# Reordering normalizations, stores and loads between the first expert stage and attention

**Profiler page.** How to read it: one execution, slowest core, us unless ns; L and a number is a source line. 1 busy time by engine, 2 the same in 40 slices (tenths; PEclk the granted TensorE clock), 3 DMA queues, 4 the chain that set the end, 5 groups by cost and what they waited for, 6 DMA issues and landing times.

```text
span 675.2 us, 14132 instructions
## 1 busy us (share of the span) xinstructions
PE 610.9 (90%) x5352; PEld 304.2 (45%) x5352; DVE 539.4 (80%) x1137; ACT 386.8 (57%) x767; POOL 188.6 (28%) x310
## 2 busy tenths in 40 slices
PE   1999995969589999999999999999999978868996
PEld 1964442643234444444444444444444334753442
DVE  6658894769568999999999999999999545455775
ACT  1400223760057888898889888888888965220000
POOL 4103582890012322222222222222312212110111
PEclk9979996985559999999999999999999998557999
DMA  8100000233310111121111111111110232200111
GB/s 261 63 0 0 1 0 0 95 110 124 141 49 12 50 55 33 35 57 50 31 40 58 42 31 49 58 36 31 54 54 9 66 81 64 73 0 0 48 31 47
DMA packets 31748, 34.40 MB, mean 51 GB/s; under 512 B 9920, under 2 KB 19904, under 8 KB 31680
## 3 DMA queue, kind: packets, MB, share of 16 engines
q1 hardware_dynamic: 31680, 33.50, 16.5%
HBM read 22.11 MB, written 10.75 MB: 49 GB/s over the span
## 4 chain that ended last, share of the span: by engine, by line
PE 79%; DVE 6%; SPq 5%; DMA 3%; issue 3%; ACT 2%; POOL 1%; POOLq 0%; DVEq 0%; ACTq 0%
PE banks L1205 23%; PE banks L1187 17%; PE banks L1093 17%; PE banks L1173 9%; PE banks L1050 3%; SPq L387 3%; PE banks L1169 2%; PE banks L1042 2%; SPq L399 2%; PE banks L1216 1%; DMA parts_dram<-parts 1%; PE banks L1122 1%; PE banks L1072 1%; PE banks L1156 1%; DVE prob L949 1%
## 5 line engine op out<-in xcount | busy, mean ns | idle before, releaser
L962 DVE TENSOR_REDUCE pmax<-banks 128x1 f32<-128x512 f32 (+2 forms) x576 | 350.3, 680 | 27.3 <-PE banks L1173 26.9
L750 ACT ACTIVATE prob<-banks 128x512 f32<-128x512 f32 x576 | 312.2, 606 | 71.4 <-PE banks L1187 64.9
L1187 PE MATMUL banks<-stack_q,stack_k 50*128 50x512 bf16 (+3 forms) x768 | 192.1, 334 | 9.6 <-DMA stack_q<-m_parts 9.4
L1173 PE MATMUL banks<-stack_k,stack_q 48*128 48x128 bf16 (+2 forms) x1280 | 198.0, 276 | 0.4 <-DVE pmax L962 0.4
L1205 PE MATMUL banks<-prob,v_st 128*32 128x256 f32 (+2 forms) x2304 | 186.9, 397 | 0.5 <-POOL prob L624 0.5
L624 POOL TENSOR_SCALAR_AFFINE_SELECT prob<-prob 128x512 f32<-128x512 f32 x128 | 79.3, 638 | 227.3 <-ACT prob L750 227.3
L1187 PEld LDWEIGHTS banks<-stack_q,stack_k 50*128 50x128 bf16 x768 | 57.0, 95 | 141.6 <-ACT prob L750 109.2
L1093 PE MATMUL banks<-ews,xnt_all 128*128 128x512 f32 x256 | 114.1, 608 | 1.1 <-DVE ews L859 1.1
L1173 PEld LDWEIGHTS banks<-stack_k,stack_q 48*128 48x128 bf16 x1280 | 88.8, 98 | 22.1 <-DVE pmax L962 12.7
L1093 PEld LDWEIGHTS banks<-ews,xnt_all 128*128 128x128 f32 x256 | 50.0, 196 | 63.7 <-issue 62.3
L1205 PEld LDWEIGHTS banks<-prob,v_st 128*32 128x32 f32 x2304 | 45.9, 108 | 54.0 <-issue 40.6
(11 more groups left out here) (99 smaller groups left out, 402.0 us busy)
## 6 DMA issues: line engine op xcount, KB each, us to landing
parts_dram<-parts SPq DMA_DIRECT2D x18, 256.0 KB
stack_q<-parts_dram SPq DMA_DIRECT2D x32, 96.0 KB
stack_k<-parts_dram SPq DMA_DIRECT2D x32, 96.0 KB
x_sb<-x SPq DMA_DIRECT2D x4, 512.0 KB, 6.5
stack_q<-parts_dram SPq DMA_DIRECT2D x32, 64.0 KB
stack_k<-parts_dram SPq DMA_DIRECT2D x32, 64.0 KB
y_dram<-y_sb SPq DMA_DIRECT2D x64, 32.0 KB
y_sb<-y_dram SPq DMA_DIRECT2D x8, 256.0 KB, 2.9
```

The lines of the kernel that those rows point to most:

```text
L750: nc.scalar.activation(prob[:, s % N_PBUF, :], st_ps[index % N_RING][:], ACT.Exp, scale=SCALE).then_inc(exp_done, 1)
L962: ins = nc.vector.tensor_reduce(pmax[:, j, qt:pieces[-1][0] + 1:step, c:c + 1], work[w][:].rearrange("p (a t) -> p a t", t=tiles * P), AX. ...
L1173: ins = nc.tensor.matmul(work[w][:, col:col + tiles * P], stack_q[r][rows, j // 2, qt * P:(qt + 1) * P], stack_k[r][rows, j // 2, k0 * P:( ...
L1187: ins = nc.tensor.matmul(st_ps[index % N_RING][:, col:col + w], stack_k[r][rows, j // 2, kt * P:(kt + 1) * P], stack_q[r][rows, j // 2, q: ...
```

**Timings so far.**

- measured, median of 3: 677.17 us
- the profiled execution's own time: 676.99 us
- its span: 675.2 us
- PE busy: 610.9 us (90%)
- DVE busy: 539.4 us (80%)
- ACT busy: 386.8 us (57%)
- POOL busy: 188.6 us (28%)
- mean granted TensorE clock: 0.91

**Task.**

```python
def ffn(x):                       # E = 8 experts, TOP_K = 2
    gate = einsum('bsd,ed->bse', x, gate_w) + gate_b
    _, idx = top_k(gate, 2)
    counts = zeros(E).at[idx.reshape(-1)].add(1.0)
    expert_out = relu(einsum('bsd,ehd->bseh', x, expert_w) + expert_b)
    return einsum('bseh,e->bsh', expert_out, counts) / idx.size

def attention(x):                 # H = 16, L = 64, DH = 8, DHE = 4
    q_lat, k_lat, v_lat = (x @ Wq_down, x @ Wk_down, x @ Wv_down)      # (b, t, H, L)
    q = concat(q_lat @ Wq_up_c, rope(q_lat @ Wq_up_e))
    k = concat(k_lat @ Wk_up_c, rope(k_lat @ Wk_up_e))
    v = v_lat @ Wv_up
    att = softmax(causal(q @ k.T / sqrt(DH)))
    return (att @ v) @ Wc

x = x + 0.5 * ffn(layernorm(x))
x = x + attention(layernorm(x))
x = x + 0.5 * ffn(layernorm(x))
```

**Modification.** ScalarE normalizes six chunks before the loop over chunks, and the last two inside its first two passes. The product for the value weights moves from ahead of the experts into the second chunk of the first expert stage. The parts in DRAM and the columns of the query and key weights are laid out so that the two heads of a half lie side by side in a row: one row of a stack is 4 KB in one piece instead of two pieces of 2 KB. The keys' parts are stored from the last to the first, so that the parts in each run of products follow each other in DRAM for queries and for keys, and no part is read several times by a broadcast. A store of parts is four DMAs instead of six. The SyncE queue loads the stacks of groups 0 and 1 one after the other, then stores batches 1 and 2, loads the first half of the first maxima, stores batch 3 and loads the second half; the wait for all batches' parts ahead of the maxima is gone, and a wait stands at the first load of each batch instead. The rotation tables are loaded by head.

```diff
-PRODUCTS = [(0, 0), (0, 1), (0, 2), (1, 0), (1, 1), (2, 0)]
+RUNS = [[(0, 2), (1, 1), (2, 0)], [(0, 1), (1, 0)], [(0, 0)]]
+PRODUCTS = [ab for run in RUNS for ab in run]
...
-STACK_PARTS = [(half, first, side, [ab[side] for ab in PRODUCTS[first:first + n]])
-               for first, n in ((0, 3), (3, 2), (5, 1)) for half in range(2) for side in range(2)]
+STACK_PARTS = [(half, PRODUCTS.index(run[0]), side, (0, 2 - run[0][1])[side], len(run))
+               for run in RUNS for half in range(2) for side in range(2)]
...
-        parts = [sb(f"parts{p}", [P, 2, 3, T], BF16) for p in range(N_PARTS)]
+        parts = [sb(f"parts{p}", [P, 3, 2, T], BF16) for p in range(N_PARTS)]
...
-        parts_dram = nc.dram_tensor("parts_dram", [3, B, 2 * G, 2, DHE * HG, T], BF16, kind="Internal").ap()
+        parts_dram = nc.dram_tensor("parts_dram", [B, 2, 3, 2, L, T], BF16, kind="Internal").ap()
...
             for table, src in ((cos_sb, cos), (sin_sb, sin)):
-                for side in range(2):
-                    sp.dma_start(table[side * L:(side + 1) * L, :], src.rearrange(
-                        "(g h f) t -> g h f t", g=G, h=2)[:, 1, :, :]).then_inc(w_loaded, 16)
+                for j in range(HG // 2):
+                    sp.dma_start(table[j:P:HG // 2, :], src.rearrange(
+                        "(g h d j) t -> g h d j t", g=G, h=2, d=DHE)[0:1, 1, :, j, :].broadcast_to(
+                            [P // DH, DHE, T])).then_inc(w_loaded, 16)
...
                 sp.wait_ge(lo_ready, 2 * (2 * it + last + 1))
                 cols = slice(first * CH, (last + 1) * CH)
-                for s in range(2):
-                    for c in range(3):
-                        sp.dma_start(parts_dram[c, it, :, s, :, cols], parts[it % N_PARTS][:, s, c, cols]).then_inc(
-                            parts_written[it], 16)
+                src = parts[it % N_PARTS]
+                sp.dma_start(parts_dram[it, 0, :, :, :, cols].rearrange("c s p t -> p (c s) t"),
+                             src[0:L, :, :, cols].rearrange("p c s t -> p (c s) t")).then_inc(parts_written[it], 16)
+                for c in range(3):
+                    sp.dma_start(parts_dram[it, 1, 2 - c, :, :, cols].rearrange("s p t -> p s t"),
+                                 src[L:P, c, :, cols]).then_inc(parts_written[it], 16)
 
             def load_stack_part(n, r, k):
-                half, first, side, of = STACK_PARTS[k]
+                half, first, side, c, count = STACK_PARTS[k]
                 stack = (stack_q[r], stack_k[r])[side]
-                src = parts_dram[of[0]:of[-1] + 1, n // G, side * G + n % G, :, :, :].rearrange(
-                    "c h (d j) t -> c (h d) j t", j=HG)[:, :, half:HG:2, :]
-                if of[0] == of[-1]:
-                    src = src.broadcast_to([len(of), DH, HG // 2, T])
+                p = (n % G * 2 + half) * DH
                 row = half * HALF_ROWS + first * DH
-                sp.dma_start(stack[row:row + len(of) * DH, :, :], src).then_inc(stack_loaded[r], 16)
+                sp.dma_start(stack[row:row + count * DH, :, :],
+                             parts_dram[n // G, side, c:c + count, :, p:p + DH, :].rearrange(
+                                 "c s (d j) t -> (c s) d (j t)", j=HG // 2)).then_inc(stack_loaded[r], 16)
 
             def load_stacks(n, r):
+                if n % G == 0:
+                    sp.wait_ge(parts_written[n // G], 2 * 64 if n == 0 else 64)
                 for k in range(N_STACK_DMA):
                     load_stack_part(n, r, k)
...
             for p in range(2):
                 store_parts(0, p, p)
-            sp.wait_ge(parts_written[0], 2 * 96)
-            load_stacks(0, 0)
-            for b in range(1, B):
+            for n in range(2):
+                load_stacks(n, n)
+            for b in range(1, B - 1):
                 store_parts(b, 0, 1)
-                if b == 1:
-                    load_stacks(1, 1)
-            for b in range(1, B):
-                sp.wait_ge(parts_written[b], 96)
-            for h in range(2):
-                load_maxima(0, 0, h)
+            load_maxima(0, 0, 0)
+            store_parts(B - 1, 0, 1)
+            load_maxima(0, 0, 1)
             group(0, 0, first=True)
...
-            for n in range(2 * PAIRS):
+            chunks = 2 * PAIRS
+            for n in range(chunks - 2):
                 normalize(n)
             copy_transposed(1, 0, 0)
-            chunks = 2 * PAIRS
             for n in range(chunks):
                 if n + 1 < chunks:
                     copy_transposed(1, (n + 1) // 2, (n + 1) % 2)
                 split_first(n, 0)
                 if n > 0:
                     for s in range(2):
                         split_second(n - 1, s)
+                if n < 2:
+                    normalize(chunks - 2 + n)
                 copy_values(n)
                 split_first(n, 1)
...
             def experts(f):
                 pe.wait_ge(cnt_ready[f], 1)
                 nc.tensor.matmul(st_ps[0][:, 0:E], ones[:], counts[:], start=True, stop=True).then_inc(cnt_sum[f], 1)
-                if f == 0:
-                    weight_product("v")
...
                             if f == 0 and s == 1:
-                                pe.wait_ge(w_ready, 2)
+                                pe.wait_ge(w_ready, 1)
                         else:
                             pe.wait_ge(exp_used[f][s], 4 * c)
+                        if f == 0 and c == 1 and s == 1:
+                            weight_product("v")
                         for t in range(TPC):
+                            if f == 0 and c == 1 and s == 1 and t == TPC - 1:
+                                pe.wait_ge(w_ready, 2)
```

More of the change, by code:

```diff
@@ L200, in build @@
         v_ps = bank[6:8]
-        w_prod_ps = {"q": bank[7][:, 0:CH // 2], "k": bank[7][:, CH // 2:CH], "v": bank[6][:, 0:C]}
+        w_prod_ps = {"q": bank[7][:, 0:CH // 2], "k": bank[7][:, CH // 2:CH], "v": bank[7][:, 0:C]}
         x_sb = sb("x_sb", [P, N_TILE, C])
@@ L219, in build @@
         up = {n: sb(f"up_{n}", [P, 2, 2, DH]) for n in "qkv"}
-        w_qk = sb("w_qk", [P, 3, 2, G, DHE, HG])
+        w_qk = sb("w_qk", [P, 3, 2, G, 2, DHE, HG // 2])
         w_v = sb("w_v", [P, C])
@@ L584, in split @@
                 atleast(pool, lo_ready, 2 * n - 2)
-                nc.gpsimd.tensor_tensor(rest[p][1], rot_a[p], parts[n // 2 % N_PARTS][:, 1, 0, chunk_cols[p]],
+                nc.gpsimd.tensor_tensor(rest[p][1], rot_a[p], parts[n // 2 % N_PARTS][:, 0, 1, chunk_cols[p]],
                                         ALU.subtract).then_inc(rest_ready[1], 1)
@@ L591, in split_last @@
                     whole = parts[n // 2 % N_PARTS]
-                    nc.gpsimd.tensor_tensor(whole[:, s, 2, chunk_cols[p]], rest[p][s], whole[:, s, 1, chunk_cols[p]],
+                    nc.gpsimd.tensor_tensor(whole[:, 2, s, chunk_cols[p]], rest[p][s], whole[:, 1, s, chunk_cols[p]],
                                             ALU.subtract).then_inc(lo_ready, 1)
@@ L688, in split_first @@
                     if n // 2 >= N_PARTS:
-                        act.wait_ge(parts_written[n // 2 - N_PARTS], 2 * 96)
+                        act.wait_ge(parts_written[n // 2 - N_PARTS], 2 * 64)
                 else:
                     act.wait_ge(rot_sum, n + 1)
-                nc.scalar.copy(parts[n // 2 % N_PARTS][:, s, 0, chunk_cols[p]], rot_a[p] if s else qk_ps[0]).then_inc(hi_ready[s], 1)
+                nc.scalar.copy(parts[n // 2 % N_PARTS][:, 0, s, chunk_cols[p]], rot_a[p] if s else qk_ps[0]).then_inc(hi_ready[s], 1)
             def split_second(n, s):
@@ L696, in split_second @@
                 act.wait_ge(rest_ready[s], n + 1)
-                nc.scalar.copy(parts[n // 2 % N_PARTS][:, s, 1, chunk_cols[p]], rest[p][s]).then_inc(mid_ready[s], 1)
+                nc.scalar.copy(parts[n // 2 % N_PARTS][:, 1, s, chunk_cols[p]], rest[p][s]).then_inc(mid_ready[s], 1)
             act.wait_ge(consts, 10)
@@ L706, in _ @@
                     for m in range(2):
-                        ins = nc.scalar.copy(w_qk[:, kind, side, :, :, 2 * m:2 * m + 2],
-                                             src[:, :, m, r, :, d:d + DHE].rearrange("p g i d -> p g d i"))
+                        ins = nc.scalar.copy(w_qk[:, kind, side, :, :, :, m], src[:, :, m, r, :, d:d + DHE])
             ins.then_inc(w_ready, 1)
@@ L1121, in products @@
                         pe.wait_ge(exp_used[0][1], 4 * 2 * PAIRS)
-                    nc.tensor.matmul(qk_ps[i], w_qk[:, i, :, :, :, :].rearrange("p s g d j -> p (s g d j)"),
+                    nc.tensor.matmul(qk_ps[i], w_qk[:, i, :, :, :, :, :].rearrange("p s g h d j -> p (s g h d j)"),
                                      xnt[p][:], start=True, stop=True).then_inc(qk_ready[i], 1)
```

**Estimate beforehand.** The prediction took three waits of TensorE between the first expert stage and the first attention scores as the cost; gains of 7 + 2 + 9 = 18 us gave 659.5 us, range 652 to 667.

**Effect.** Change in run time: -3.0%.

The kernel after the change takes 657.62 us (median of four executions, 654.19 to 657.97), against 677.2 us for the kernel before; the ratio is 0.9698 (95% interval 0.9657 to 0.9739), or about 20 us less. The profiled execution took 657.87 us, with a span of 656.1 us.

What follows compares the result with a forecast made beforehand.

Steps and rivals of the forecast that it cites:

- the term for the SyncE queue: Before the first group's maxima: TensorE's 9.4 us wait goes nearly whole, as they no longer wait for batches 1 to 3; 9 us.
- Seven us from ScalarE's two normalizations in the loop: Before the first query and key products: TensorE goes on near 103 us, rotation starts about 107.5, loop ends some 7 us earlier.
- Two us from the wait of 4.6 us for the first stacks: Before the first stacks: stores come with the chunks, eight instead of twelve, so most of TensorE's 4.6 us idle shrinks; 2 us.
- Nothing later eats the gain up: After the first scores: the attention groups keep their work, so the 18 us gained before them stays.
- The strongest way to the other side: TensorE's clock stays at the lower level some 45 us longer, losing about 21 us, giving 680 us; slower had chance 0.03.

**Why the prediction was right, and where its reason was wrong.**

The change makes the kernel faster, 657.62 us against 677.2, and the main cause is two waits of TensorE in front of attention, removed by two parts of the change that are worth about as much each. One is ScalarE's order: with all eight normalizations put back ahead of the chunk loop the kernel took 662.21 us, at 0.9817 of the time before instead of 0.9698, and TensorE again waited 8.4 us for its first transposed chunk. The other is the shape in which the parts are written to DRAM: the kernel before with only that shape changed, a store going to 16 blocks of rows instead of 8, took 665.0 us (ratio 0.9858), and the kernel with the new orders gained the same from it (0.9868 without, 0.9719 with). The change's own layout, whose stores have 64 rows outermost, gave as much by itself (666.36 us, 0.9876). The new order of the SyncE queue adds little: put back to the old one, the kernel took 656.28 us (ratio 0.9702), the same within the intervals. Only with ScalarE's old order was it seen to be worth something: the new layout with both old orders took 666.36 us, and with the new order of the queue (and the value weights' product moved) 662.21 us, by the ratios some 4 us, give or take 3.4.

- *The forecast of 659.5 us, between 652 and 667, faster.* It held. The sum of 18 us was near the 20 measured, in part by luck: the term for the SyncE queue had the wrong reason, the first score came 21.7 us earlier, 3.7 more than the sum, and 2.6 of that were lost again behind it.
- *Seven us from ScalarE's two normalizations in the loop.* Right, by its mechanism and its size. VectorE starts to rotate at 107.80 us instead of 114.87, 7.1 us earlier, and starts its last rotation of the loop at 137.08 instead of 145.31. With the old order put back the time rose by 0.0119 of 677 us, some 8 us, give or take 4; part of that may be weight products that ran 3 us longer in the profiled execution for a cause not found. With the new layout and the old order of the SyncE queue on both sides, the new order of ScalarE (with the value weights' product moved) was worth some 12 us, give or take 4 (ratios of 0.9876 without it and 0.9702 with it). In another pair, the new shape in DRAM with the old orders (0.9858) and with the new ones (0.9719), both orders together are worth about 9 us.
- *Two us from the wait of 4.6 us for the first stacks.* Too small. The wait fell to 0.5 us, and the first pass for the maxima starts at 137.4 us instead of 149.7: 12.3 us, of which 7.1 are ScalarE's. The prediction counted four stores less. The runs point to the way the stacks are read, though none changed it alone: with the new orders and the new shape, but with the old reads, TensorE still waited 3.7 us for the first stacks; with the change's stores and reads, in pieces of 2 KB as before, it waited 0.4 us. The new reads have no broadcasts, and they have up to six pieces outermost where the old ones had up to three parts; which of the two counts was not tried. In the first 6 us of these loads the share of the DMA engines was 0.18 with the old layout and 0.28 after the change.
- *Nine us from the wait for the maxima, because the SyncE queue no longer waits for all parts.* This is the step that failed. The 9.4 us did go, but mostly not by that. With the new order of the queue and the old shape TensorE still waited 6.8 us: the maxima's 4 KB were issued right behind batch 3's stores, without any wait, and landed 8.39 us later, behind 1.5 MB. With the new shape and the old order of the queue, wait for all parts included, TensorE did not wait for the maxima at all; with the change's whole layout and the old order it waited 2.8 to 3.0 us, and that last part is what the new order took away. The trace of the kernel before had shown the cause: 9.33 us from the issue of the last store to its landing, at a DMA share of 0.52 that stood still through the whole stretch (a piece of the chain of waits, and a window):

```profile
174.74 9.33 DMA parts_dram<-parts
```

```profile
170.00:175.00 5.00, 4.71 (x25) 2.13 (x25) 4.96 (x10) 0.26 (x1) 0.42 (x2) 0.50 0.52 197
```

Here a share that stayed near one half while transfers queued up was the mark of stores that half of the DMA engines carried: with 16 blocks it rose to 0.99. The prediction read only whom the queue waited for, and not why the stores took so long.

- *Nothing later eats the gain up.* Not quite. The first score starts 21.7 us earlier and the span is 19.1 us shorter. TensorE's clock, granted at 0.50 (1.2 GHz) through most of the pass for the maxima in both kernels, rose some 22 us into the scores after the change and 18 us before it; the first group took 1.5 us longer (29.9 against 28.4 us from the first score), and about one more went in the last expert stage, whose first products started 20.4 us earlier and whose first store to the output 19.1 us earlier. Groups in between take 23.1 us each in both.
- *The strongest way to the other side, a lower clock kept for 45 us longer.* It went that way, but by a few us: the same row of 45 matmuls in 5 us, against 74 in 5 us after the rise, was seen only until about 188 us, where the clock rose.

The Trainium skill, page "DMA: Bandwidth & Descriptors", section "Why a DMA increments its semaphore by 16 and not by 1", says that a copy runs on the largest number of DMA engines, up to 16, that divides the sizes of the slowest dimension on both its sides. The traces agree: 8 blocks gave a share of 0.52 and about 195 GB/s, 16 blocks 0.99 and 345 GB/s in the same stage. The stores of the kernel after, with 64 rows outermost, kept the share as high, though they moved fewer bytes in the time than the 16 blocks did, for a cause not found:

```profile
145.00:150.00 5.00, 4.84 (x20) 1.67 (x19) 4.96 (x10) 0.00 (x0) 0.41 (x2) 0.50 0.97 232
```

The section "Rules for kernel authors" of the same page of the Trainium skill names a leading broadcast of a few copies as another way to be confined to a few engines, which agrees with the 0.18 against 0.28 of the first loads, as far as these two shares show it.

**What to carry to other kernels.**

When a transfer lands late, look at the DMA share of the stretch beside the wait: a share that sits near one half while the queue is full is a reason to try another shape of the access before another order; here 16 blocks or 64 rows outermost, instead of 8 blocks, brought the share from 0.52 to 0.99 and 0.97. Taking a wait out of a DMA queue gains only what the transfers behind it do not wait for in the DMA engines themselves; for a 4 KB load behind 1.5 MB of stores TensorE still waited 6.8 us, against 9.4 with the wait. And work that an engine does early for a later stage belongs behind the first step of what TensorE waits for: two normalizations moved behind it gave about 8 us here. Parts of a change need not add up: the new order of the SyncE queue gave nothing measurable beside the new order of ScalarE, and about 4 us without it.

**What the runs showed of the hardware.**

- The pace at which SyncE gets its stores off follows the DMA engines: twelve stores of 256 KB took 14.71 us to issue with 8 blocks and 9.77 us with 16.
- Fewer DMAs are not faster by themselves. The change's four DMAs for a batch took 5.9 us to issue (0.63 and 5.26), six with 16 blocks 4.04 us for the same bytes. A high DMA share is not throughput either: while these stores ran, it was 0.97 at 232 GB/s for the four and 0.99 at 345 GB/s for the six. The kernel's time was the same within the intervals (0.9698 and 0.9719).
- TensorE's clock stood at 0.50 through the first pass for the maxima, from its start or a few us into it, though in the kernel after the rows show the engine busy for 4.8 to 4.9 of every 5 us there. It rose 9 to 22 us into the scores, each kernel seen in one profiled execution. A first score 2.2 us later, with the queue's order put back, did not end the first group later: the clock rose 15 us into the scores there and 22 in the kernel after.
- In two of the profiled executions, with the layout alone and without ScalarE's order, the weight products of queries and keys took 3.46 and 3.60 us instead of 2.29 and 1.95 at a granted clock of 1.00, and VectorE began to rotate 2 to 3 us later than in the kernel before, which has the same order of ScalarE. The cause was not found.
